# A local-attention stage: three moves in the order of the work, and maxima of two tensors in place of a clamp and a copy

**Trace summary.** One profiled execution on the slowest core, in us unless ns is written; L12 is line 12 of the kernel. 1 busy time (PEld: TensorE's weight loads), 2 busy tenths in 40 slices (PEclk: granted clock), 3 DMA queues, 4 the chain that ended last, 5 costly groups with the idle time before them and its releaser, 6 DMA issues.

```text
span 5229.4 us, 147819 instructions
## 1 busy us (share of the span) xinstructions
PE 4552.6 (87%) x66028; PEld 2558.5 (49%) x66028; DVE 3477.3 (66%) x4345; ACT 2782.4 (53%) x3047; POOL 2108.1 (40%) x1137
## 2 busy tenths in 40 slices
PE   6898689977468999999999999469999999999998
PEld 3444343333135555555555555235555555555554
DVE  4365446532437777778777776457778777787774
ACT  1242124524136666666666665236666666666664
POOL 0010000000025656556565654035656565665653
PEclk7698679967569999999999999669999999999999
DMA  2000000000001111111111111101111111211111
GB/s 70 1 1 1 0 0 1 1 0 0 0 26 33 29 51 33 28 50 33 50 30 51 32 29 29 43 13 31 30 50 31 52 30 29 54 28 50 33 30 28
DMA packets 78100, 144.48 MB, mean 28 GB/s; under 512 B 18728, under 2 KB 24944, under 8 KB 75824
## 3 DMA queue, kind: packets, MB, share of 16 engines
q1 hardware_dynamic: 77488, 135.23, 10.1%
HBM read 39.75 MB, written 1.05 MB: 8 GB/s over the span
## 4 chain that ended last, share of the span: by engine, by line
PE 48%; issue 26%; DVE 14%; ACT 6%; POOL 5%; DMA 0%; SPq 0%; DVEq 0%; POOLq 0%; ACTq 0%
PE psum L1042 8%; PE psum L1067 7%; PE psum L1011 5%; PE psum L1113 4%; PE psum L1025 4%; ACT arena L1215 4%; POOL arena L1479 3%; DVE arena L1310 3%; DVE arena L1317 3%; PE psum L1159 2%; PE psum L1108 2%; DVE arena L1343 2%; PE psum L524 2%; PE psum L1055 2%; PE psum L1094 2%
## 5 line engine op out<-in xcount | busy, mean ns | idle before, releaser
L1473 POOL TENSOR_TENSOR arena<-arena 128x1024 f32<-128x1024 f32 x384 | 722.3, 1902 | 811.0 <-ACT arena L1222 811.0
L1467 POOL TENSOR_TENSOR arena<-arena 128x1024 f32<-128x1024 f32 x384 | 906.9, 2362 | 41.8 <-DVE arena L1343 41.7
L1339 DVE TENSOR_TENSOR arena<-psum,arena 128x1024 f32<-128x1024 f32 x384 | 467.2, 1217 | 624.7 <-ACT arena L1215 624.7
L1479 POOL TENSOR_TENSOR arena<-arena 128x1024 f32<-128x1024 f32 x192 | 365.1, 1901 | 561.8 <-DVE arena L1327 561.8
L1215 ACT ACTIVATE arena<-psum 128x1024 f32<-128x1024 f32 x384 | 390.6, 1017 | 330.7 <-PE psum L1042 329.3
L1055 PE MATMUL psum<-w_ident,arena 128*128 128x128 f32 x3072 | 406.6, 276 | 107.8 <-ACT arena L1228 107.8
L1228 ACT ACTIVATE arena<-psum 128x1024 f32<-128x1024 f32 x384 | 391.6, 1020 | 188.2 <-PE psum L1055 188.2
L1055 PEld LDWEIGHTS psum<-w_ident,arena 128*128 128x128 f32 x3072 | 347.5, 142 | 249.3 <-issue 248.5
L1343 DVE TENSOR_TENSOR arena<-psum,arena 128x1024 f32<-128x1024 f32 x384 | 466.3, 1214 | 0.0
L1350 DVE TENSOR_REDUCE arena<-arena 128x16 f32<-128x1024 f32 x384 | 457.4, 1191 | 0.0
L1094 PEld LDWEIGHTS psum<-arena 64*64 64x64 f32 x24576 | 398.1, 136 | 102.0 <-issue 102.0
(11 more groups left out here) (262 smaller groups left out, 8193.6 us busy)
## 6 DMA issues: line engine op xcount, KB each, us to landing
arena<-arena SPq DMA_DIRECT2D x672, 128.0 KB, 2.4
deep_wqkv<-in_deep_wqkv SPq DMA_DIRECT2D x6, 1536.0 KB, 7.1
arena<-in_deep_wqkv SPq DMA_DIRECT2D x6, 1536.0 KB, 6.9
arena<-arena SPq DMA_DIRECT2D x96, 64.0 KB, 2.0
deep_wo<-in_deep_wo SPq DMA_DIRECT2D x6, 512.0 KB, 7.4
arena<-in_deep_wo SPq DMA_DIRECT2D x6, 512.0 KB, 7.4
deep_w<-in_deep_w SPq DMA_DIRECT2D x6, 341.0 KB, 7.5
arena<-in_deep_w SPq DMA_DIRECT2D x6, 341.0 KB, 7.5
```

The source lines that it names most:

```text
L1339: nc.vector.tensor_tensor(turned[:, hs, :].rearrange("p h (a e) -> p h a e", a=2), swapped, sin, ALU.mult).then_inc(de.deep_rope_parts, 1)
L1467: nc.gpsimd.tensor_tensor(roped[a % 2][:, hs, :], roped[a % 2][:, hs, :], turned[:, hs, :], ALU.add).then_inc(de.deep_summed, 1)
L1473: nc.gpsimd.tensor_tensor(roped[a % 2][:, hs, :], roped[a % 2][:, hs, :], over(h_inv[a % 2][:, hs], [P, LHEADS, LD]), ALU.mult).then_inc(d ...
L1479: nc.gpsimd.tensor_tensor(flat[j % 2], flat[j % 2], over(row_inv, R), ALU.mult).then_inc(de.deep_probs_ready, 1)
```

**Starting point.**

| what | value |
|---|---|
| time, median of 3 runs | 5233.91 us (5233.2 to 5235.97) |
| the profiled execution | 5231.14 us, its span 5229.4 us |
| mean granted TensorE clock | 0.911 |
| busy: TensorE matmul | 4552.6 us (87%) |
| busy: VectorE | 3477.3 us (66%) |
| busy: ScalarE | 2782.4 us (53%) |
| busy: GpSimd | 2108.1 us (40%) |
| 3900 to 5200 us (deep steps alone): TensorE busy | 1219.89 of 1300 us, granted clock 1.00 |
| the same stretch: VectorE, ScalarE, GpSimd busy | 999.69, 844.69, 759.56 us |

**Computes.**

```python
def rotate_half(x):
    x1, x2 = jnp.split(x, 2, -1)
    return jnp.concatenate([-x2, x1], -1)

def local_attention(q, k, v):          # windows of 32, each sees itself and the one before
    bq = q.reshape(b, h, nw, w, d)
    bk2, bv2 = look(k.reshape(b, h, nw, w, d)), look(v.reshape(b, h, nw, w, d))
    sim = jnp.einsum('bhwie,bhwje->bhwij', bq, bk2) * QK_SCALE
    sim = jnp.where(mask, -jnp.finfo(sim.dtype).max, sim)
    attn = jax.nn.softmax(sim, -1)
    out = jnp.einsum('bhwij,bhwje->bhwie', attn, bv2)
    return out.reshape(b, h, n, d)

def attn_layer(x, Wqkv, qs, ksc, Wo):
    q, k, v = jnp.split(x @ Wqkv, 3, -1)               # 16 heads of 64
    q = l2norm(q) * qs                                 # x / max(norm, 1e-12)
    k = l2norm(k) * ksc
    q = q * cos * scale + rotate_half(q) * sin * scale
    k = k * cos * inv + rotate_half(k) * sin * inv
    return local_attention(q, k, v).reshape(b, n, INNER) @ Wo

def ffn_layer(x, g, bln, W1, b1, W2, b2):
    hg = layernorm(x, g, bln) @ W1 + b1
    a, gate = jnp.split(hg, 2, -1)
    return a * jax.nn.gelu(gate, approximate=False) @ W2 + b2

for i in range(6):
    x = attn_layer(shift_tokens(x), Wqkv[i], q_scale[i], k_scale[i], Wo[i]) + x
    x = ffn_layer(shift_tokens(x), ln_g[i], ln_b[i], W1[i], b1[i], W2[i], b2[i]) + x
```

**Modification.** On VectorE the row sums and their reciprocals of tile s - 2 come ahead of k's rotary products (before, this was so at t = 3 alone, and there behind the attention's addition; now they come ahead of that too). On TensorE and ScalarE the turn of q of tile s - 1, and its copy, come ahead of the second product of tile s and its square. The clamp of the squared norms and the shifted copy of a unit's input become maxima of two tensors (`tensor_tensor` with `max`): the clamp against a constant tile that GpSimd fills once, the copy as the maximum of a tensor with itself.

```diff
--- before.py
+++ after.py
@@ -71,6 +71,7 @@
         z = sb("z", [P, NB * T])
         eps = sb("eps", [P, 1])
         minus_half = sb("minus_half", [P, TILES])
+        floor = sb("floor", [P, 2 * LHEADS])
         xc = sb("xc", [P, T])
         xc_sq = sb("xc_sq", [P, T])
         std = sb("std", [P, TILES])
@@ -1177,10 +1178,10 @@
                     a_pe(pe, c, n - 2, 2)
                 if t == 3 and begun:
                     wo_rest_pe(pe, c, n - 1)
+                if 0 <= s - 1 < ALL:
+                    turn_pe(pe, c, s - 1, 0)
                 if s < ALL:
                     qk_pe(pe, c, s, 1)
-                if 0 <= s - 1 < ALL:
-                    turn_pe(pe, c, s - 1, 0)
                 if 0 <= s - 3 < ALL:
                     mix_open_pe(pe, c, s - 3)
                 if t == 1 and ending:
@@ -1288,10 +1289,10 @@
                 if 0 <= s - 2 < ALL:
                     value_act(act, c, s - 2)
                     exp_act(act, c, s - 2)
+                if 0 <= s - 1 < ALL:
+                    turn_act(act, c, s - 1, 0)
                 if s < ALL:
                     square_act(act, c, s, 1)
-                if 0 <= s - 1 < ALL:
-                    turn_act(act, c, s - 1, 0)
                 if t == 1 and ending:
                     gelu_act(act, c, n - 2, 0)
                     gelu_act(act, c, n - 2, 1)
@@ -1352,7 +1353,7 @@
         def norms_dve(dve, c, a):
             i = c * ALL + a
             dve.wait_ge(de.deep_sq_summed, 2 * i + 2)
-            nc.vector.tensor_scalar(h_low, h_sum, NORM_FLOOR, None, ALU.max).then_inc(de.deep_clamped, 1)
+            nc.vector.tensor_tensor(h_low, h_sum, floor[:, :], ALU.max).then_inc(de.deep_clamped, 1)
             dve.wait_ge(de.deep_clamped, i + 1)
             if a >= 1:
                 dve.wait_ge(de.deep_inv_ready, i)
@@ -1406,8 +1407,9 @@
             if n >= 2:
                 dve.wait_ge(de.deep_v_ready, TILES * (g_ - 1))
             apart(dve)
-            nc.vector.tensor_copy(xs[n % 2][0:64, WIN:WIN + T], z_of(n)[0:64, :]).then_inc(de.deep_shifted, 1)
-            nc.vector.tensor_copy(xs[n % 2][64:P, WIN + 1:WIN + T], z_of(n)[64:P, 0:T - 1]).then_inc(de.deep_shifted, 1)
+            for rows, to, src in ((slice(0, 64), slice(WIN, WIN + T), slice(0, T)), (slice(64, P), slice(WIN + 1, WIN + T), slice(0, T - 1))):
+                zu = z_of(n)[rows, src]
+                nc.vector.tensor_tensor(xs[n % 2][rows, to], zu, zu, ALU.max).then_inc(de.deep_shifted, 1)
 
         def deep_dve(dve, c):
             dve.wait_ge(de.deep_pads_zeroed, DEEP_PADS * (c + 1))
@@ -1433,15 +1435,12 @@
                     squares_dve(dve, c, s, 0)
                 if t == 2 and ending:
                     hidden_dve(dve, c, n - 2, 2)
+                if 0 <= s - 2 < ALL:
+                    row_sum_dve(dve, c, s - 2)
                 if t == 3 and begun:
                     attn_dve(dve, c, n - 1)
-                if s < ALL and t != 3:
+                if s < ALL:
                     parts_dve(dve, c, s, 1)
-                if 0 <= s - 2 < ALL:
-                    row_sum_dve(dve, c, s - 2)
-                if s < ALL and t == 3:
-                    parts_dve(dve, c, s, 1)
-                if s < ALL:
                     squares_dve(dve, c, s, 1)
                     norms_dve(dve, c, s)
                 if t == 0 and ending:
@@ -1597,7 +1596,7 @@
             sp.dma_start(out, x[:, :]).then_inc(g.stored, 16)
             sp.wait_ge(g.stored, 16)
 
-        PADS = 3
+        PADS = 4
 
         @block.gpsimd
         def _(pool):
@@ -1605,6 +1604,7 @@
             nc.gpsimd.memset(xn[:, 0:1], 0.0).then_inc(g.pads_zeroed, 1)
             nc.gpsimd.memset(minus_half[:, :], -0.5).then_inc(g.pads_zeroed, 1)
             nc.gpsimd.memset(eps[:, :], LN_EPS).then_inc(g.pads_zeroed, 1)
+            nc.gpsimd.memset(floor[:, :], NORM_FLOOR).then_inc(g.pads_zeroed, 1)
             pool.wait_ge(g.pads_zeroed, PADS)
             call = 0
             for kind, u, n, k, other in plan:
```

**Predicted.** TensorE was taken to pace the deep stage. Of 222 us of its waits, 29 us for q's turn and 20 us for waits that stay were taken off: about 173 us gained, 5060 us predicted, range 5025 to 5105.

**After the run.** The edit saved 2.3% of the run time.

The changed kernel takes 5112.76 us (median of four runs, 5111.11 to 5127.81) against 5234.94 us, a ratio of 0.9769 (95% interval 0.9746 to 0.9792): about 122 us faster. That is less than the 173 us forecast, and just above the range (5025 to 5105).

A forecast was written before the change was run, and what follows sets the result against it.

The forecast's parts named there:

- Main cause of the gain: Deep stage, TensorE: waits ahead of the head turns (107.8 us) and the turn of the probabilities (114.7 us) both go.
- The step that failed: Clamp and shifted copies on VectorE, which was said not to pace the deep stage: worth nothing by themselves.
- The form of the clamp: Clamp on VectorE as a maximum of two tensors: given no gain or loss by itself.
- q's turn waiting for GpSimd's scaling: TensorE, ahead of the second product: an added wait of 0.2 us in three of four steps, 29 us.
- The 20 us set aside for leftover waits: TensorE in the deep stage: 20 us taken off the gain for waits that stay.
- k's square and products: Deep stage: k's square and parts come a little later, off the path, with no cost given.

**Why the forecast had the direction right and the gain too large.**

**Main cause of the gain, as forecast.** TensorE sets the pace of the deep stage, and before it lost 107.8 us ahead of the head turns, waiting for ScalarE's copy out of the one turn buffer, and 114.7 us ahead of the turn of the probabilities, waiting for GpSimd's division. In the changed kernel these are 4.3 and 4.0 us. The kernel became 122 us faster (ratio 0.9769, 0.9746 to 0.9792): less than the 222 us of these two waits, because two other waits of TensorE came up in their place, 54.2 and 46.0 us.

**The step that failed: the clamp was taken to be off the path.** The forecast said that VectorE does not pace and that the clamp is worth nothing by itself, so it had no term for what stands behind the clamp. In the changed kernel the clamp at the end of a unit's first step starts while GpSimd adds k's rotary products and ends 0.05 us after GpSimd does: 1.41 us for 32 numbers in each partition; all 192 clamps of the run end so, 45 to 55 ns after that addition. Behind it, in each engine's fixed order, stand the layer norm's scale (VectorE), the affine (ScalarE) and ScalarE's copy of the probabilities, for which the next product of TensorE waits 1.24 us; over the run this wait is 54.2 us. With the clamp taken out and all else of the change kept, that wait is 1.3 us and the time 5056.56 us, 56 us less: this is the gap between the forecast 5060 and the measured 5113. Before the change the clamp was held too, in that step 0.90 us behind the division, but TensorE waited for the same division, and the wait for ScalarE's copy of the probabilities was 1.3 us in the whole run. The faster division moved the clamp onto GpSimd's next and longer instruction and took away what had hidden it.

**The form of the clamp.** The forecast gave the two-tensor forms no worth, and that held: the three moves with the old clamp and copies take 5120.48 us (ratio 0.9782, 0.9758 to 0.9805), not to be told from the whole change. The clamp takes 1330 ns there as `tensor_scalar`, 1341 ns as the maximum of two tensors. The Trainium skill, SBUF — State Buffer, section "Who interferes with whom", says that a VectorE instruction with two inputs in SBUF contends with a GpSimd instruction that reads SBUF. By the same section of the Trainium skill, `tensor_scalar` can contend as well, when it runs in a two-port mode. This case's traces agree: 1341 and 1330 ns, both ending with GpSimd's instruction, while with the clamp out a reciprocal (one input) in the same place took 353 ns on average under a running GpSimd. Which mode the old clamp ran in, no run shows. No run here shows the clamp itself with GpSimd idle, but the same trace has two-tensor operations on 128x32 numbers in another sublayer (`tensor_tensor(one1, one1, one2, ALU.add)`), with GpSimd idle for over 18 us on either side, and they take 192 ns; so, as an estimate from these two durations, all but about 0.2 us of the 1.3 us is the hold. That the shared ports are what holds it is read from where the clamp ends and from the Trainium skill; no run here separates it from another cause that would let go at the same moment.

**A term mis-sized: q's turn waiting for GpSimd's scaling.** Forecast at 0.2 us in three of four steps, 29 us; measured 46.0 us: about 31 us in the second of a unit's four steps (some 0.7 us in each of 43 units), and nearly all the rest at the start of the two calls. In that second step ScalarE's square of q, from which that scaling gets its norms, comes late behind the same affine and copy; this is read from one step's timeline, and no run separates it. With the clamp out the wait is 39.4 us. The 20 us set aside for leftover waits measured 8.3, so these two misses nearly cancel by luck (49 us forecast, 54.3 measured), and the missing term is what put the forecast out.

**The moves depend on each other.** The forecast priced them as one. Run apart, beside a kernel before of 5238.03 us, the row sums ahead of k's products alone bring 95 us (5143.45 us, ratio 0.9817, 0.98 to 0.9833). q's turn ahead of the second product alone costs 135 us (5372.74 us, ratio 1.0257, 1.024 to 1.0274): k's square and products come later, and with the row sums still behind them the division does too; TensorE's wait for it rises from 114.7 to 234.9 us, and in a unit's first step it grew to about 3.2 us, behind which TensorE ran near half its clock for some us in most units (in one, the four products took 3.62 us in place of 1.88, at a granted clock of 0.54). So k's square and products, which the forecast called off the path, are off it only with the row sums moved. On top of the row sums, the same move is worth 23 us with the old clamp and copies (5143.45 - 5120.48) and 31 us in the whole change (5143.45 - 5112.76): it takes away 114.9 us of waits for the copy and gets 46.0 us for GpSimd's scaling and 21 us more behind the clamp (33.0 to 54.2).

**What to carry to other kernels.**

When a wait of the pacing engine is taken away, follow what else was finishing during that wait: whatever hid behind it (here the clamp, scale, affine and copy, in the fixed orders of two engines) becomes the next wait, and needs a term of its own. An instruction held by another engine showed no idle time here: it showed as too long a duration (1.3 us for 32 numbers in each partition, where 192 ns do with GpSimd idle) with its end on another engine's end, so look for short instructions with long durations before calling an engine free. Moves of the order are not to be priced one by one and added: one of these costs 135 us alone and is worth 23 to 31 us with the other.

**What the runs showed of the hardware that was not expected.**

With q's turn moved alone, TensorE waited 2.9 to 3.2 us for the division once in each of 44 units. In 36 of them the four products behind the wait all ran at about half speed (near 1060 ns each in place of 592), and in one of them the granted clock read 0.54; in four only some of the products did, and in four none did: a wait of 3.17 us at 3753.25 us was followed by four products in 1.88 us at a granted clock of 1.00. So waits of the same length mostly, and not always, brought the clock down from 2.4 to 1.2 GHz, and what decided it stays open. TensorE's busy time rose by 107 us. The 44 waits of 1.2 to 1.6 us in the next step were followed by no slower product.

`tensor_copy` of 64x512 in the unit's shifted input took 2140 ns on average in the kernel before and 444 ns with only the moves made: by the timeline the slow ones start under GpSimd's rotary sum of k and end behind it (4257.15 to 4259.40 in one step, the rotary sum from 4256.76 to 4259.12). Another `tensor_copy` of the same size, into `xn`, went the other way with the moves, from 419 to 1518 ns, and 46 of its 48 now end 0.28 us behind GpSimd's division. So it is the place that changed, not the copy.
